# States of the third chunk of a sequence gathered in one stage, and the carried sums put side by side

### What is the reference?

```python
# first block, x: (128, 64, 256)
ctx   = causal_ema(x, tau_ctx)
gated = x * sigmoid(concat([x, ctx]) @ Wg.T + bg)
mod   = 0.5 + sigmoid(gelu(x @ Wn1.T + bn1) @ Wn2.T + bn2)          # (b, t, d), d = 128
traces = vmap(lambda tau, m: causal_ema(gated * m[..., None], tau))(tau_raws, moveaxis(mod, -1, 0))
temporal = einsum('dbtc,dc->btc', traces, softmax(blend, axis=0))
gate = sigmoid(temporal @ Wtemp.T + btemp)
soma = gelu(x @ Wsoma.T + bsoma)
x = x + layernorm((soma * gate) @ Wout.T) * gamma + beta
# second block, by language
h = relu(x @ W1[lang] + b1[lang])
x = x + layernorm(x + h @ W2[lang] + b2[lang]) * gamma[lang] + beta[lang]
```

### What does the change do?

The early stages now write the two states of a sequence in the same order for both sets, and the late states of both sets are computed in one third stage, which fills four banks of 512 columns. `blended` holds six groups instead of four, so that no group is written over inside a pass. The carried sums of both sets for the last chunk go into one bank in one stage, and the sum for the chunk before it follows in the next stage, both at the end of the pass. ScalarE copies them in that order. The order of work in the lists of TensorE, ScalarE, GpSimd and VectorE is another throughout the pass, and the order of the banks with it. The number of matmuls is as before. Empty lines and the diff's own headers are left out.

```diff
 ACT_FILLS = fills("""
-    grows:0-1 n1:0 n2:0-1 carry:0 yT:0-1 w1:0 carry:1 soma:0-1
+    grows:0 n1:0 grows:1 n2:0-1 yT:0-1 w1:0 carry:0-1 soma:0-1
 """)
 DVE_FILLS = fills("""
-    lag0:0-2 modT:0 lag0:3-5 state0:0-7 lag0:6-8 lag1:0-1 state1:0-3 lag1:2-3 state1:4-7 lag1:4-8 carryT:0-2
+    lag0:0-3 modT:0 lag0:4 state0:0-3 lag0:5-8 state1:0-3 lag1:0-3 state2:0-3 lag1:4-8 carryT:0-2
 """)
...
-blended = sb("blended", [P, 4, 2, 2, E])
+blended = sb("blended", [P, 6, 2, 2, E])
...
-    def states(s, h, i):
-        if h == 0 and i == 0:
+    def states(s, h):
+        if h < 2:
+            pe.wait_ge(act_taken, s.act("grows", h) + 1)
+        if h == 0:
             pe.wait_ge(dve_taken, s.dve("modT") + 1)
-        if i == 0:
-            pe.wait_ge(act_taken, s.act("grows", h) + 1)
-        if i == 0:
-            fill_dve(s.dve(f"state{h}", 3))
-            for k in range(2):
-                for q in range(2):
-                    for b in range(2):
-                        rows_b = early_rows(q, b)
-                        at = (h ^ k) * E
-                        m = pe.matmul(v_bank(s, f"state{h}", 2 * q + b)[:, at:at + E],
-                                      modrows[rows_b, k, h + 2 * q, :], grows[rows_b, h + 2 * q, :], start=True, stop=True)
-                        if k == 1:
-                            m.then_inc(dve_filled, 1)
-            return
-        fill_dve(s.dve(f"state{h}", 7))
-        for q in range(2):
-            for b in range(2):
-                rows_b = late_rows(q, b)
-                pe.matmul(v_bank(s, f"state{h}", 4 + 2 * q + b)[:, 0:E], modrows[rows_b, 0, h + 2 * q, :],
-                          grows[rows_b, h + 2 * q, :], start=True, stop=True).then_inc(dve_filled, 1)
-    def carried(s, h):
-        if s is FIRST:
-            pe.wait_ge(carrypow_ready, 3)
-        fill_act(s.act("carry", h))
-        pe.wait_ge(dve_taken, s.dve(f"state{h}", 7) + 1)
-        bank = a_bank(s, "carry", h)
-        def from_states(at, group, start, stop):
-            powers = carrypow[:, at * L:(at + 2) * L]
+        fill_dve(s.dve(f"state{h}", 3))
+        for k in range(2):
             for q in range(2):
                 for b in range(2):
-                    tile = slice(2 * L * (2 * q + b), 2 * L * (2 * q + b + 1))
-                    last = pe.matmul(bank[tile, 0:E], powers, blended[:, group, q, b, :], start=start, stop=stop)
-            return last
-        from_states(3, 1, True, False)
-        last = from_states(5, 3, False, True)
-        if h == 1:
+                    if h < 2:
+                        rows_b, table, p = early_rows(q, b), k, h + 2 * q
+                    else:
+                        rows_b, table, p = late_rows(q, b), 0, k + 2 * q
+                    m = pe.matmul(v_bank(s, f"state{h}", 2 * q + b)[:, k * E:(k + 1) * E], modrows[rows_b, table, p, :],
+                                  grows[rows_b, p, :], start=True, stop=True)
+                    if k == 1:
+                        m.then_inc(dve_filled, 1)
+    def carried(s, i):
+        if s is FIRST and i == 0:
+            pe.wait_ge(carrypow_ready, 3)
+        fill_act(s.act("carry", i))
+        pe.wait_ge(dve_taken, s.dve("state1" if i else "state2", 3) + 1)
+        bank = a_bank(s, "carry", i)
+        if i == 0:
+            for h in range(2):
+                for at, group in ((3, 2 * h + 1), (5, 4 + h)):
+                    for q in range(2):
+                        for b in range(2):
+                            tile = slice(2 * L * (2 * q + b), 2 * L * (2 * q + b + 1))
+                            last = pe.matmul(bank[tile, h * E:(h + 1) * E], carrypow[:, at * L:(at + 2) * L],
+                                             blended[:, group, q, b, :], start=(at == 3), stop=(at == 5))
+        else:
             for b in range(2):
                 for q in range(2):
-                    for i in range(2):
-                        tile = slice(2 * L * (2 * q + i), 2 * L * (2 * q + i + 1))
-                        last = pe.matmul(bank[tile, E:2 * E], carrypow[:, L * (1 - b):L * (3 - b)],
-                                         blended[:, 2 * i, q, b, :], start=(b == 0), stop=(b == 1))
+                    for h in range(2):
+                        tile = slice(2 * L * (2 * q + h), 2 * L * (2 * q + h + 1))
+                        last = pe.matmul(bank[tile, 0:E], carrypow[:, L * (1 - b):L * (3 - b)],
+                                         blended[:, 2 * h, q, b, :], start=(b == 0), stop=(b == 1))
         last.then_inc(act_filled, 1)
     def carried_T(s, i):
-        pe.wait_ge(act_taken, s.act("carry", min(i, 1)) + 1)
+        pe.wait_ge(act_taken, s.act("carry", i // 2) + 1)
         fill_dve(s.dve("carryT", i))
         for e in range(EH):
             last = pe.transpose(v_bank(s, "carryT", i)[:, e * P:(e + 1) * P], carry[:, i, e * P:(e + 1) * P], ident[:])
...
             if s.front:
                 stage(s, *k)
-        heavy(lag_banks, 0, 0, 2)
+        heavy(lag_banks, 0, 0, 1)
         if s is FIRST:
             front_soma(FILL, 0)
-            pe.wait_ge(dve_const, dve_step("decays2"))
-        heavy(lag_banks, 0, 2, 3)
-        if s is FIRST:
             front_soma(FILL, 1)
         heavy(g_rows, 0)
-        heavy(g_rows, 1)
+        heavy(lag_banks, 0, 1, 2)
+        if s is FIRST:
+            pe.wait_ge(dve_const, dve_step("decays2"))
+        heavy(lag_banks, 0, 2, 4)
         heavy(mod_turned)
         tail(tail_temporal, 0)
-        heavy(lag_banks, 0, 3, 6)
+        heavy(lag_banks, 0, 4, 5)
         tail(tail_temporal, 1)
-        heavy(states, 0, 0)
+        heavy(states, 0)
         front(front_n1)
         tail(tail_out, 0)
-        front(front_mod)
-        heavy(states, 0, 1)
+        heavy(lag_banks, 0, 5, 6)
+        heavy(g_rows, 1)
         tail(tail_out, 1)
         if s is FIRST:
             biases_by_language()
         heavy(lag_banks, 0, 6, 9)
-        heavy(lag_banks, 1, 0, 2)
         front(front_gate, 0, 0)
+        front(front_mod)
+        heavy(states, 1)
         front(front_gate, 0, 1)
-        heavy(states, 1, 0)
-        heavy(carried, 0)
+        heavy(lag_banks, 1, 0, 3)
         tail(tail_yT, 0)
+        front(front_gate, 1, 0)
+        heavy(lag_banks, 1, 3, 4)
+        front(front_gate, 1, 1)
         tail(tail_yT, 1)
-        heavy(lag_banks, 1, 2, 4)
-        front(front_gate, 1, 0)
-        heavy(states, 1, 1)
+        heavy(states, 2)
         tail(tail_w1)
-        front(front_gate, 1, 1)
         heavy(lag_banks, 1, 4, 9)
         tail(tail_w2)
+        heavy(carried, 0)
         heavy(carried, 1)
+        front(front_soma, 0)
         heavy(carried_T, 0)
-        front(front_soma, 0)
         heavy(carried_T, 1)
         front(front_soma, 1)
         heavy(carried_T, 2)
...
         act.wait_ge(act_filled, s.act("carry", i) + 1)
         if i == 0:
-            act.activation(carry[:, 0, :], a_bank(s, "carry", 0)[:, 0:E], ACT.Copy).then_inc(act_taken, 1)
+            act.activation(carry[:, 0:2, :], a_bank(s, "carry", 0)[:].rearrange("r (a c) -> r a c", a=2), ACT.Copy)\
+                .then_inc(act_taken, 1)
         else:
-            act.activation(carry[:, 1:, :], a_bank(s, "carry", 1)[:].rearrange("r (a c) -> r a c", a=2), ACT.Copy)\
-                .then_inc(act_taken, 1)
+            act.activation(carry[:, 2, :], a_bank(s, "carry", 1)[:, 0:E], ACT.Copy).then_inc(act_taken, 1)
     def one_pass(s):
         def heavy(stage, *k):
...
             if s.front:
                 stage(s, *k)
+        front(x_high)
         heavy(g_rows, 0)
         tail(temporal_gate, 0)
         tail(temporal_gate, 1)
+        tail(out_squares, 0)
+        front(front_hidden)
+        tail(out_squares, 1)
         heavy(g_rows, 1)
-        front(x_high)
-        front(front_hidden)
-        tail(out_squares, 0)
         front(front_mod)
-        front(mod_high)
-        tail(out_squares, 1)
-        heavy(carried, 0)
+        tail(y_turned, 0)
         if s is FIRST:
             biases_by_language()
         front(front_gate, 0)
-        tail(y_turned, 0)
+        front(mod_high)
         tail(y_turned, 1)
         tail(adapter_hidden)
         front(front_gate, 1)
+        heavy(carried, 0)
         heavy(carried, 1)
         front(front_soma, 0)
         front(front_soma, 1)
...
             if s.front:
                 stage(s, *k)
-        heavy(add_lags, 0, 1, 5)
+        front(x_low)
+        heavy(add_lags, 0, 1, 3)
         tail(x_plus_beta)
+        heavy(add_lags, 0, 3, 4)
         tail(first_rstd, 0)
-        heavy(add_lags, 0, 5, 6)
-        front(x_low)
-        heavy(add_lags, 0, 6, 8)
+        heavy(add_lags, 0, 4, 8)
         tail(first_rstd, 1)
         heavy(add_lags, 0, 8, 9)
         tail(y_sum, 0)
         tail(y_sum, 1)
-        heavy(add_lags, 1, 1, 2)
+        heavy(add_lags, 1, 1, 4)
         front(mod_low)
-        heavy(add_lags, 1, 2, 9)
+        heavy(add_lags, 1, 4, 9)
         tail(second_rstd, 0)
```

(53 more changed lines are left out.)

### What does the profiler show before the change?

How to read it: one execution, slowest core, us unless ns; L and a number is a source line. 1 busy time by engine, 2 the same in 40 slices (tenths; PEclk the granted TensorE clock), 3 DMA queues, 4 the chain that set the end, 5 groups by cost and what they waited for, 6 DMA issues and landing times.

```text
span 747.4 us, 16393 instructions
## 1 busy us (share of the span) xinstructions
PE 706.2 (94%) x5202; PEld 525.4 (70%) x5202; DVE 606.8 (81%) x1572; ACT 301.1 (40%) x578; POOL 565.7 (76%) x649
## 2 busy tenths in 40 slices
PE   6799999999999999999999999999999999999753
PEld 4576777778677777767777776777777677777541
DVE  5775897888979788897978889797888979788753
ACT  7613525262342526244253624435361443532121
POOL 3756878869787896978789697868969787896833
PEclk9999999999999999999999999999999999999986
DMA  4304123242433324233332414233242423323231
GB/s 127 86 1 138 34 79 120 63 145 59 118 100 84 115 64 143 61 124 94 90 109 73 140 57 128 86 87 112 79 134 59 125 88 97 103 58 132 59 121 57
DMA packets 79061, 70.04 MB, mean 94 GB/s; under 512 B 40308, under 2 KB 66687, under 8 KB 78975
## 3 DMA queue, kind: packets, MB, share of 16 engines
q1 hardware_dynamic: 78830, 68.86, 30.6%
q10 hardware_dynamic: 144, 0.13, 0.1%
HBM read 60.57 MB, written 8.39 MB: 92 GB/s over the span
## 4 chain that ended last, share of the span: by engine, by line
PE 66%; DVE 19%; issue 7%; POOL 3%; ACT 2%; SPq 2%; DMA 1%; DVEq 0%; ACTq 0%; POOLq 0%
PE vbank L443 15%; PE xbank L443 12%; PE xbank L580 7%; PE xbank L570 7%; PE vbank L476 5%; PE vbank L643 4%; DVE prod L1213 3%; DVE stats L1255 3%; DVE xbank L1300 3%; PE vbank L652 3%; DVE xbank L1305 3%; PE abank L596 2%; POOL temporal L1090 2%; PE abank L589 2%; PE abank L528 2%
## 5 line engine op out<-in xcount | busy, mean ns | idle before, releaser
L1090 POOL TENSOR_TENSOR temporal<-temporal,prod 128x480 f32<-128x480 f32 (+14 forms) x480 | 350.6, 730 | 111.7 <-DVE prod L1215 73.3
L443 PE MATMUL vbank<-mods,lagw 128*128 128x512 f32 (+8 forms) x864 | 228.9, 382 | 4.4 <-DVE temporal L1361 1.0
L443 PEld LDWEIGHTS vbank<-mods,lagw 128*128 128x128 f32 x864 | 144.7, 191 | 26.8 <-DVE temporal L1361 9.1
L1213 DVE TENSOR_TENSOR prod<-vbank,g 128x480 f32<-128x480 f32 (+7 forms) x256 | 136.5, 533 | 15.7 <-PE vbank L476 13.5
L443 PE MATMUL xbank<-xs,wg 128*128 128x512 f32 x360 | 96.6, 410 | 0.0
L476 PE MATMUL vbank<-mod,lagw_far 128*128 128x32 f32 (+6 forms) x448 | 91.7, 286 | 0.0
L1339 DVE TENSOR_TENSOR blended<-vbank,bw 128x512 f32<-128x512 f32 x128 | 79.4, 682 | 8.1 <-PE abank L669 6.7
L476 PEld LDWEIGHTS vbank<-mod,lagw_far 128*128 128x128 f32 x448 | 81.5, 191 | 4.6
L1113 POOL TENSOR_TENSOR rows<-y,rows 128x1024 f32<-128x1024 f32 x30 | 70.8, 2379 | 6.7 <-DVE y L1285 6.7
L443 PEld LDWEIGHTS xbank<-xs,wg 128*128 128x128 f32 x360 | 64.4, 189 | 14.5 <-issue 0.3
L1215 DVE TENSOR_TENSOR prod<-vbank,g 128x32 f32<-128x32 f32 (+6 forms) x224 | 62.9, 281 | 0.0
(11 more groups left out here) (140 smaller groups left out, 1150.2 us busy)
## 6 DMA issues: line engine op xcount, KB each, us to landing
rows<-in_rows SPq DMA_DIRECT2D x128, 192.0 KB, 3.2
w<-in_w SPq DMA_DIRECT2D x256, 64.0 KB, 2.6
xT<-in_xT SPq DMA_DIRECT2D x16, 512.0 KB, 3.9
xn<-in_x SPq DMA_DIRECT2D x16, 512.0 KB, 4.1
out_dram<-y SPq DMA_DIRECT2D x15, 512.0 KB, 3.1
blended<-in_wgT SPq DMA_DIRECT2D x1, 512.0 KB, 5.6
out_dram<-y SPq DMA_DIRECT2D x2, 256.0 KB, 2.2
blended<-in_wsT SPq DMA_DIRECT2D x1, 256.0 KB, 4.7
```

What stands on the lines that cost most here:

```text
L443: last = pe.matmul(out, w(a), x(b), start=start and i == 0, stop=stop and i == 2)
L1090: pool.tensor_tensor(to, to, frm, ALU.add).then_inc(lags_added, 1)
L1213: last = dve.tensor_tensor(to[:, :, NI * j:HT], bank[:, :, NI * j:HT], g[s.par][:, e, :, 0:HT - NI * j], ALU.mult)
```

### How long did it take before?

| | before |
|---|---|
| time, median of 3 runs | 748.84 us |
| profiled execution: its own time, its span | 749.19 us, 747.4 us |
| busy, share of the span: TensorE | 706.2 us, 94% |
| VectorE | 606.8 us, 81% |
| GpSimd | 565.7 us, 76% |
| ScalarE | 301.1 us, 40% |
| stretch 304 to 348 us: TensorE, VectorE, GpSimd busy | 43.79, 37.19, 35.40 us of 44 |
| stretch 0 to 40 us: TensorE busy | 28.38 us of 40 |
| stretch 700 to 748 us: TensorE busy | 26.37 us of 48 |
| chain that ended last: TensorE, VectorE, issue, GpSimd | 66%, 19%, 7%, 3% |
| granted TensorE clock over the span | 0.984 |

### What happened to the run time?

Faster: a run takes 1.5% less time than it did.

The kernel takes 738.83 us (median of five runs, 737.14 to 739.2), against 749.71 us (748.8 to 750.74) for the kernel before on the same chip. The ratio is 0.985, with a 95% interval of 0.9835 to 0.9865, so 10.9 us are gone. The profiled span fell from 747.4 to 737.0 us. The prediction was 743 us, between 735 and 750.

What follows compares the result with a forecast made beforehand. The prediction took TensorE to bound the kernel, with waits through VectorE at each pass's end. From 748.8 us it took 3 for the joined stage and 3 for waits: about 743 us, 8 times in 10 between 735 and 750.

Steps and rivals of the forecast that it cites:

- the joined late stage shortens it by 0.20 us a pass: Late states on TensorE: two half stages (1.28 us) become one full stage (1.08), about 3 us over 16 passes.
- the carried sums "only move": Carried sums on TensorE: they keep their 24 matmuls and only change place; no saving was counted.
- the sum: The forecast's arithmetic: 748.8 us less 3 for the joined stage and 3 for waits, about 743.
- 0.2 us a pass of waits would be won: TensorE's weight loads waiting for VectorE: the new order wins 0.2 us a pass, 3 us in all.
- the 1.3 us a pass: TensorE's weight loads waiting for products ahead of the states and carried adds: 21 us in all, the most winnable there.
- the cover: Row transposes, now between first and second lag bank, were to cover the second wait, for the carried adds (1.1 us).
- the way to the other side: Later carried adds delay lag banks three and four, 0.3 us a pass beyond all gains: 753 us; slower, chance 0.16.
- 9 us of blends off the path: VectorE: eight blends of 256 columns become four of 512, 0.59 us a pass, some 9 us, nearly all off the path.

Runs made afterwards that it cites:

- its control: Kernel after with a lag bank and the second turn of y moved by one place on TensorE, joined late stage kept: 739.19 us, ratio to before 0.9869.

### Why was the prediction right in direction and range and short by half in size?

The main cause of the 10.9 us is that TensorE gets through a pass in 42.65 us in place of 43.44, with the same matmuls. Two things make this, about equal in size. The first three lag banks and the row transposes take 0.43 us less, mostly because the second lag bank no longer waits for VectorE's first carried add. The states, the carried sums and the turn of y (its transposes) take 0.49 us less (0.21, 0.13 and 0.15), because the stages of small tiles, with 32 rows or 32 columns, are four in place of six (the carried stages at the end of the pass counted as one). The other stages give 0.13 us back in sum.

The first part is shown by the kernel before with one group of row transposes put ahead of that bank and nothing else changed: it took 744.62 us, 5.5 less than before and half of the gain. The second is shown for the joined late stage: with the late states in two half stages again in the new order the kernel took 750.56 us, where its control with the joined stage took 739.19. Where the stages stand matters as much. With the joined stages in the old order the kernel took 755.35 us, 5.2 slower than before, since less work then stood behind the second states to cover their blends. Open is whether half stages would lose less elsewhere: of the 0.68 us that they cost a pass, 0.21 is in the stages themselves, 0.27 is a wait for VectorE at the place chosen, and the rest lies in the work beside them; no other place was tried for halves with blends of their own. The 0.28 us of the carried sums and the turn of y are read from the starts alone.

**Right: TensorE bounds the kernel and the joined late stage shortens it by 0.20 us a pass.** The states take 3.44 us a pass before and 3.23 after, 0.21 less. A half stage takes 0.64 us although a full one takes only 1.07, so by these two figures some 0.2 us of a stage do not depend on its length and are paid twice. The weight loads show where such time can lie: in the middle of the run they mostly idle 0.33 to 0.41 us where a stage of another tile shape begins, while between stages of 128 x 128 most loads follow at once. The Trainium skill says on "TensorEngine Tiling (Array Packing)", under Key Properties, that a change of the tiling mode drains TensorE; the trace agrees at most changes, with those 0.33 to 0.41 us, but shows no such idle time where the adapter's 64 x 64 stage begins (361.02 us in the kernel before).

**Wrong in size: the carried sums "only move".** Their matmuls do, but the stage in the middle of the pass had ends of its own. The carried sums fell from 2.86 to 2.73 us a pass, and the turn of y, which had stood right behind that stage with weight loads idle 0.41 and 0.22 us, from 1.05 to 0.90: 0.28 us a pass that the sum left out.

**Wrong in size: 0.2 us a pass of waits would be won.** The prediction took 0.2 of the 1.3 us a pass that weight loads wait for VectorE. Of these, the wait of the second lag bank for the first carried add, 0.56 us in a pass, was TensorE's time for the most part: with the first row transposes put in front of that bank, the kernel before took 0.39 us a pass less. In the kernel after, the first three lag banks and the row transposes take 3.33 us where they took 3.76. The reason given for it was wrong too: the prediction named the transposes as the cover, but with them put back behind the second lag bank the kernel after took 737.44 us, no longer than with them in front. What removed the wait is the carried stage moved from the middle to the end of the pass. With that move and the joined stages in the old order, and the transposes where they were, the wait was gone too: the six large matmuls of the first two lag banks took 1.47 us in place of 1.87. In the kernel after, TensorE needs 7.88 us from its last lag bank to the first of the next pass, 0.91 more than before, and VectorE, 0.17 us later only, now starts its first carried add 0.22 us ahead of that bank and not 0.54 behind. The other part of the 1.3 us was not won: the weight loads of the first states idle 0.76 us before and after, and the product of `temporal` ahead of them takes TensorE 1.81 us in both.

**Not borne out: the way to the other side.** The later second and third carried adds were to hold up the third and fourth lag banks. No wait for them is among the lists of the kernel after: these adds end at 365.37 and 366.56 us, and the banks start at 365.98 and 366.83, since VectorE reaches the first add 0.76 us earlier against the first lag bank than before. What could have made the change slower was another thing, which the prediction did not see: a full stage fills the whole ring of four banks, and the lag bank behind it waits for the blends unless other work stands between. With the joined stages in the old order, where the carried stage no longer stood there, this idled TensorE for 0.62 us a pass.

**Of no weight: VectorE's time.** The sum put 9 us of blends off the path. The two blend groups fell from 79.4 + 46.5 to 121.6 us, by 4.3 only, because the mean times that the sum used overlap from one blend to the next and a busy time counts the overlap once. VectorE's busy time did not fall at all (606.8 and 606.7 us), and yet the kernel became faster.

Not everything was won. In each pass of the kernel after TensorE idles 0.41 us ahead of the second states, for a product of VectorE; it stands against a wait of like size for ScalarE that went (an output product took 2.07 us before and takes 1.64). Followed back, the new wait lies at the end of a chain through a load. The chain of the kernel after in one pass (start us, us, what):

```profile
319.66 3.75 DMA xT<-in_xT
323.44 1.07 ACT xs L887
...
324.64 2.19 POOL xs L1050
326.84 1.19 POOL temporal L1082
...
336.16 0.68 DVE blended L1327
336.84 0.43 DVE prod L1205
...
341.21 1.15 PE vbank L644 x16
```

GpSimd now takes the rest of the next x ahead of its lag adds, and so these, VectorE's products and the second states stand behind the load of x. How much of the 0.41 us another place for it would give back was not tried.

### What carries over to other kernels?

Price a stage of small tiles by the difference of starts to the next stage, not by its matmuls: here two half stages took 1.28 us where a full one took 1.07, and in both kernels that cut the joined stage in two, waits for VectorE came on top (0.77 and 0.27 us a pass). A stage that fills the whole bank ring needs other work behind it for as long as the consumer takes to free the first bank, so joining stages and ordering the work anew belong together: the stages alone made this kernel 5.2 us slower. A wait of the weight loads can be real time on an engine that shows 99% busy: compare the length of a pass by starts.

### What did the runs show of the hardware that was not expected?

TensorE's busy share hid waits. The kernel before showed 43.79 us busy in 44, yet one move of a transpose took 0.39 us off each pass, at a place where the timeline showed no idle time and only the weight loads showed a wait of 0.56 us. The timeline shows six matmuls of two lag banks as one entry of 2.03 us, where six of the same shapes take 1.55 in the kernel after: the ends of matmuls are modelled and reach past the start of the next, so most of the wait lies inside the entry.
